# Splitting weight loads of 97 and 105 partitions, and moving the experts' weight preparation to step 0

### Which function is being tuned?

```python
def _L0_ffn_ref(x, router_w, router_b, expert_w, expert_b):
    scores = jnp.einsum('bsh,eh->bse', x, router_w) + router_b
    probs = jax.nn.softmax(scores, axis=-1)
    top_probs, expert_ids = jax.lax.top_k(probs, K)          # K = 2
    y = jnp.einsum('bsh,edh->bsed', x, expert_w) + expert_b
    out_k = jnp.take_along_axis(y, expert_ids[..., None], axis=2)
    w = top_probs / (jnp.sum(top_probs, axis=-1, keepdims=True) + 1e-09)
    out = jnp.einsum('bsk,bskh->bsh', w, out_k)
...
h = _L0_tok_ref(...)                          # embedding
h = h + _L0_attn_ref(_layernorm(h), ...)      # stage B
h = h + _L0_ffn_ref(_layernorm(h), ...)       # stages C (router) and X (experts)
h = h + _L1_attn_ref(_layernorm(h), ...)      # stages N, D
h = h + _L1_ffn_ref(_layernorm(h), ...)       # stages E, O
```

### What does the change do?

The second part of a weight with bias rows is loaded in two transfers, the first with a multiple of 16 partitions (96 of 97 or of 105) and the second with the rest (1 or 9). The loads of the groups "values" and "switch" are issued in step 2 of the SyncE program in place of step 1, behind the frames of clip 2. The experts' and the router's high parts leave ScalarE's step 1; VectorE makes high and low parts of both at the end of its step 0, with a wait for the loads there. The counts of the semaphore `s_high` follow.

```diff
--- before.py
+++ after.py
@@ -237,6 +237,7 @@
 
             return bank[0:rows, 0:2 * n].rearrange("p (t n) -> p t n", t=2)
 
+        ve_high = sem("ve_high")
         s_load = {g: sem(f"s_load_{g}") for g in ("front", "attention", "experts", "values", "switch")}
         s_ones = sem("s_ones")
         s_high = sem("s_high")
@@ -319,7 +320,9 @@
 
             if bias is None:
                 return [(dst[:, :, :], src.rearrange("(t p) n -> p t n", t=2))]
-            return [(dst[:, 0, :], src[0:KA, :]), (dst[0:bias, 1, :], src[KA:KA + bias, :])]
+            even = bias // 16 * 16
+            return [(dst[:, 0, :], src[0:KA, :]), (dst[0:even, 1, :], src[KA:KA + even, :]),
+                    (dst[even:bias, 1, :], src[KA + even:KA + bias, :])]
 
         LOADS = {
             "front": [(ident_sb[:, :], ident), (dft_sb[:, :], dft), (mel_sb[0:2 * BINS, 0:MEL], mel_w),
@@ -337,9 +340,7 @@
         LOADED = {g: 16 * len(loads) for g, loads in LOADS.items()}
 
 
-        SPLITS = {1: [(router_f, router_h, EXPERT_SCALE, True, "experts"),
-                      (expert_f, expert_h, EXPERT_SCALE, True, "experts")],
-                  2: [(wv_f, wv_h, VALUE_SCALE, False, "values"), (qk_f, qk_h, 1.0, False, "attention")],
+        SPLITS = {2: [(wv_f, wv_h, VALUE_SCALE, False, "values"), (qk_f, qk_h, 1.0, False, "attention")],
                   3: [(switch_f, switch_h, 1.0, True, "attention"), (w1_f, w1_h, HIDDEN_SCALE, True, "switch")]}
         OUT_WEIGHTS = 3
 
@@ -363,7 +364,11 @@
                 if first(j, 1):
 
                     sp.wait_ge(s_ones, 1)
-                    for group in ("attention", "experts", "values", "switch"):
+                    for group in ("attention", "experts"):
+                        for dst, src in LOADS[group]:
+                            sp.dma_start(dst, src).then_inc(s_load[group], 16)
+                if first(j, 2):
+                    for group in ("values", "switch"):
                         for dst, src in LOADS[group]:
                             sp.dma_start(dst, src).then_inc(s_load[group], 16)
                 if e is not None:
@@ -1045,6 +1050,13 @@
                                                 ALU.mult, ALU.subtract)
                 last.then_inc(s_split, 1)
 
+            def high_weights(full, parts, scale):
+
+                dve.tensor_scalar(parts[:, 0, :], full[:, 0, :], scale, None, ALU.mult)
+                for p in (0, KB):
+                    dve.tensor_scalar(parts[p:p + KB, 2, :], full[0:KB, 1, :], scale, None, ALU.mult)
+                return dve.tensor_scalar(parts[0:KG, 3, :], full[0:KG, 1, :], scale, None, ALU.mult)
+
             def low_parts(bank, parts):
 
                 dve.tensor_tensor(parts[:, 2, :], bank[:, 0:TOKENS], parts[:, 0, :], ALU.subtract)
@@ -1315,12 +1327,20 @@
                     dve.wait_ge(ve_combined, 8 * x_ + 8)
                     statistics(2, h2[xp], x_, own)
                     own = own + 2
+                if first(j, 0):
+
+                    dve.wait_ge(s_load["experts"], LOADED["experts"])
+                    for full, parts in ((router_f, router_h), (expert_f, expert_h)):
+                        high_weights(full, parts, EXPERT_SCALE).then_inc(ve_high, 1)
+                    for n_, (full, parts) in enumerate(((router_f, router_h), (expert_f, expert_h))):
+                        dve.wait_ge(ve_high, n_ + 1)
+                        low_weights(full, parts, EXPERT_SCALE, True)
                 if isinstance(j, int) and j in SPLITS:
                     for n_, (full, parts, scale, bias, _) in enumerate(SPLITS[j]):
                         dve.wait_ge(s_high, sum(len(SPLITS[i]) for i in SPLITS if i < j) + n_ + 1)
                         low_weights(full, parts, scale, bias)
                 if first(j, OUT_WEIGHTS):
-                    dve.wait_ge(s_high, 7)
+                    dve.wait_ge(s_high, 5)
                     dve.scalar_tensor_tensor(w2_l[:, :, :], w2_sb[:, :, :], OUT_SCALE, w2_h[:, :, :],
                                              ALU.mult, ALU.subtract)
                     dve.scalar_tensor_tensor(b2_h[32:KB2, :], b2_f[32:KB2, :], OUT_SCALE, b2_h[32:KB2, :],
```

### What did one profiled run look like?

How to read it: one execution, slowest core, us unless ns; L and a number is a source line. 1 busy time by engine, 2 the same in 40 slices (tenths; PEclk the granted TensorE clock), 3 DMA queues, 4 the chain that set the end, 5 groups by cost and what they waited for, 6 DMA issues and landing times. The chain is left out here.

```text
span 824.0 us, 19033 instructions
## 1 busy us (share of the span) xinstructions
PE 749.2 (91%) x6292; PEld 665.5 (81%) x6292; DVE 688.5 (84%) x2711; ACT 555.0 (67%) x1348; POOL 316.9 (38%) x664
## 2 busy tenths in 40 slices
PE   4387899999999999999999999999999999998865
PEld 2276788888988888888988888888898888887654
DVE  1278999999999999899999999999999999998641
ACT  4346576777776777677777777676777777756653
POOL 3113444344444334333444434334444434433321
PEclk9999999999999999999999999999999999999995
DMA  3200001100010011110011011110011001000000
GB/s 97 73 2 16 16 16 26 25 23 19 20 26 22 19 26 25 26 25 18 19 25 25 16 25 25 25 27 20 17 24 25 20 22 26 20 20 21 20 15 14
DMA packets 45996, 19.98 MB, mean 24 GB/s; under 512 B 35848, under 2 KB 45440, under 8 KB 45898
## 3 DMA queue, kind: packets, MB, share of 16 engines
q1 hardware_dynamic: 45898, 18.77, 9.4%
HBM read 6.32 MB, written 6.14 MB: 15 GB/s over the span
## 5 line engine op out<-in xcount | busy, mean ns | idle before, releaser
L761 PE MATMUL bank_x<-expert_h,y_s 128*125 128x384 f16 x1024 | 211.8, 329 | 6.6 <-DVE h L1088 6.6
L419 POOL TENSOR_SCALAR var_eps<-moments 125x2 f32<-125x2 f32 x128 | 30.5, 238 | 388.2 <-issue 319.0
L761 PEld LDWEIGHTS bank_x<-expert_h,y_s 128*125 128x125 f16 x1024 | 132.4, 137 | 33.2 <-DVE h L1088 13.1
L1083 DVE SCALAR_TENSOR_TENSOR h<-bank_x,mix_w,h 125x192 f32<-125x192 f32 x256 | 93.9, 407 | 3.4 <-PE bank_x L761 1.7
L423 POOL TENSOR_TENSOR rdev<-var_eps,minus_half 125x2 f32<-125x2 f32 x128 | 91.9, 718 | 10.8 <-POOL var_eps L419 0.2
L1088 DVE SCALAR_TENSOR_TENSOR h<-bank_x,mix_w,h 125x192 f32<-125x192 f32 x256 | 93.9, 408 | 0.0
L1057 DVE BATCH_NORM_STATS2 stats<-h 125x6 f32<-125x192 f32 x256 | 79.4, 352 | 6.7 <-ACT h L632 2.4
L761 PE MATMUL bank_x<-expert_h,y_g 97*125 97x384 f16 x256 | 84.3, 329 | 0.0
L768 PE MATMUL bank_c<-y_s,w_h 128*128 128x250 f16 x512 | 74.9, 275 | 4.1 <-ACT units_h L667 2.7
L768 PEld LDWEIGHTS bank_c<-y_s,w_h 128*128 128x128 f16 x512 | 50.6, 104 | 13.2 <-ACT units_h L667 3.7
L1070 DVE TENSOR_SCALAR y<-h,moments,rdev 125x192 f32<-125x192 f32 x128 | 50.6, 436 | 5.0 <-POOL rdev L423 4.0
(11 more groups left out here) (218 smaller groups left out, 2242.0 us busy)
## 6 DMA issues: line engine op xcount, KB each, us to landing
out<-out_sb SPq DMA_DIRECT2D x32, 187.5 KB
frame_sb<-in_x SPq DMA_DIRECT2D x32, 97.7 KB
xn_t<-xn_tok SPq DMA_TRANSPOSE x64, 2.4
expert_f<-in_expert_w SPq DMA_DIRECT2D x1, 768.0 KB
expert_f<-in_expert_w SPq DMA_DIRECT2D x1, 582.0 KB
w_sb<-in_w SPq DMA_DIRECT2D x1, 384.0 KB
w_f<-in_w SPq DMA_DIRECT2D x1, 256.0 KB
w_f<-in_w SPq DMA_DIRECT2D x1, 210.0 KB
```

The costliest lines, as they stand in the source:

```text
L761: last = pe.matmul(out_ap, a_, w_, start=(n == 0), stop=(n == len(five) - 1))
L1083: dve.scalar_tensor_tensor(h2[xp][:, t, :], bank_x[t][0:T, 0:C], mix_w[xp][:, t, 2 * pair:2 * pair + 1], so_far[:, t, :], ALU.mult, ALU.ad ...
```

### What were the times without the change?

| | before |
|---|---|
| time, median of 3 runs | 824.57 us (824.45 to 824.83) |
| profiled execution's own time | 825.84 us |
| its span | 824.0 us |
| busy: TensorE matmul / VectorE / ScalarE / GpSimd | 749.2 / 688.5 / 555.0 / 316.9 us |
| granted clock of TensorE | 0.987 |
| loads of the experts' weights | 768.0 KB (128 partitions) and 582.0 KB (97 partitions) |
| TensorE's first matmul of step 1 / of step 2 / of step 3 | at 19.84 / 41.59 / 61.85 us |
| VectorE's moments in step 0 end, its next instruction starts | 14.31 us, 25.74 us |
| issue of the experts' two loads ends | 10.0 us |

### Faster or slower?

The kernel now needs 1.3% less time.

| | before | after |
|---|---|---|
| time, median (lowest to highest) | 824.60 us (824.45 to 824.83, 4 runs) | 813.94 us (813.78 to 814.77, 4 runs) |
| ratio to before, 95% interval | | 0.9873 (0.9855 to 0.989) |
| profiled execution's own time / its span | 825.84 / 824.0 us | 813.94 / 812.1 us |
| experts' weights in memory, first use | 37.51 us | 16.30 us |
| VectorE begins step 2 | 47.37 us | 35.18 us |

A forecast was written before the change was run, and what follows sets the result against it. The prediction took the start, where alone the change acts, to be bound by the experts' load; step 2 starting near 36.6 in place of 47.37 us saves 10.8 us: 824.6 - 10.8 = 813.8 us, between 811.0 and 817.0.

The forecast's parts named there:

- The load: Start: 582 KB of the experts' weights, spread over all DMA engines at 266 GB/s, take 2.2 us, landing at 16 to 17 us.
- The weight work on VectorE: End of step 0: four large high parts, two low ones and the router's, 8 to 11.5 us, ending at 25 to 28 us.
- This lateness: VectorE's step 1, where work came at 25.74 us before: late by 0 to 2.5 us, likely 1.
- The upper bound for the high parts: VectorE's weight work: the low parts' 1.76 us as upper bound, about 1 us each if copying is quicker.
- The start of step 2: VectorE's low parts of the tokens start near 36.6 in place of 47.37 us, 10.8 us less.
- transposes and copies: Step 2, from 33 us plus step 1's delay: transposes and ScalarE's copies need 2.6 us before VectorE's low parts.
- Carried through to the end: Steady pipeline after the start: left alone by the change, so what the start loses goes through to the end.
- the sum: Whole kernel: 824.6 - 10.8 = 813.8 us.
- The slower side: Whole kernel: the load is slow for another reason than its 97 partitions; about 836 us, slower given chance 0.05.
- The rival: Load still lands at 37.5 us; VectorE begins step 1 near 48 us, step 2 some 11 us later; slower 0.05.
- Slack of the other weights: Values and switch weights go out a little later but are first needed after their step's other work, with slack.

### Why was the prediction right?

**The main cause, stated outright.** Before the change the experts' weights were loaded partly in one transfer of 97 partitions, which one of the 16 DMA engines carried at 25 to 31 GB/s, so it landed at 37.5 us; step 1 of the pipeline was over by then, and step 2, the first that needs these weights, had to wait for it and for the weights made from it until 47.37 us. The change removes both waits. With the loads divided and nothing else the kernel took 818.73 us (the same chip's before: 825.2 us) and step 2 began at 41.24 us; with the whole change it took 813.94 us and step 2 began at 35.18 us. At the start of step 2 each wait is thus worth 6.1 us, but not at the end: by the start of step 3 (65.22 us before, 58.51 us with the loads divided, 53.46 us with the whole change) the load has brought 6.7 us and the move 5.1 us. In the times the load brought 6.5 us; the move brought 4.1 us, which is 818.73 us against the 814.67 us of a kernel on the same chip that has the move as well and issues the other weights in their old order. Where the move loses about 1 us in step 2 no run shows. With the early weight work and the load undivided the kernel took 833.97 us: the two halves of the change are not independent, the second pays only because of the first.

**The load.** The forecast read from the fall of the rate to 25 GB/s that one or two engines carried the rest, and put the landing at 16 to 17 us. It was 16.30 us, and it was one engine. The stretch that the forecast read as 25 to 90 GB/s also holds slices of 179 and 120 GB/s, in which other weights passed; the expert rows went at 26 GB/s, one at a time. Which property of 97 does it, the forecast left open. It is not that 97 is no multiple of 16: divided as 64 and 33 the weights landed at 17.61 us and the kernel took 814.5 us. Divided as 60 and 37 they landed at 25.10 us and it took 821.93 us. 97 and 37 are prime, 33 is 3 x 11, and this fits a rule by which the number of engines is the largest one up to 16 that divides the partitions evenly. The Trainium skill, page DMA: Bandwidth & Descriptors, section Why a DMA increments its semaphore by 16 and not by 1, states that rule for the outermost dimension of both sides of a transfer, here the partitions (96 or 128 go to 16 engines, 127 to one). By it 33 partitions go to 11 engines and 37 to one. The traces agree: a DMA share of 0.06 to 0.07, and one expert row at a time, while the 97 or the 37 partitions ran alone, and 10 to 12 rows at a time at the end of the 33. So the rule is borne out here at three numbers of partitions, 97, 37 and 33; that a prime number counts and not some other property of 97 and 37 rests on these and on the page.

**The weight work on VectorE.** The forecast said 8 to 11.5 us, from 16 or 17 us on, with an end at 25 to 28 us and step 1 late by about 1 us. This lateness is the term that was mis-sized. The work took 8.5 us and ended at 24.80 us, ahead of the 25.72 us at which step 1 had work for VectorE, so step 1 was not late at all. The forecast's own shortest terms, 16 and 8 us, add up to 24 us, so its 25 us was too high as the lower end. The low parts, 1.75 us each, had been in the trace. The upper bound for the high parts had been taken from them; the two large ones took 0.95 and 0.96 us, near the about 1 us that the forecast allowed for, and the two of 64 partitions 2.65 us together. The Trainium skill, page VectorE: DVE Perf Modes, section The perf-mode tier table (the rule you actually need), lists `tensor_scalar` on float32 in SBUF at twice the rate of `tensor_tensor`, which reads two tensors. The trace agrees in kind: the high parts, a `tensor_scalar`, took 0.95 us for 128 partitions by 1536, and the low parts, which read two tensors, 1.75 us.

**The start of step 2.** Forecast 36.6 us, measured 35.18 us, so 12.2 us were won at this point and not 10.8 us. 1 us of the difference is the lateness that did not come about, 0.4 us are transposes and copies in less than the allowed 2.6 us.

**Carried through to the end.** That nothing behind the start changes holds to within half a microsecond: the lead is 12.19 us in step 2, 11.76 us in step 3, 11.91 us at the last output. That the predicted 813.8 us meets the measured 813.94 us so closely is in part luck: the sum left out 1.4 us at the start, and against it stand 0.4 us lost in step 2 and executions of the same kernel that differ among themselves by about a microsecond (the one of before that was profiled lay 1.2 us above its median).

**The slower side.** The rival was a load that still lands at 37.5 us, with a time of 836 us. Loading the 97 partitions in one transfer again is that case: VectorE stood still for 23.20 us, and the kernel took 833.97 us. The mechanism was the one described, but its sizes were too high: VectorE began step 1 at 45.27 us in place of about 48 us, because the high parts are quicker than the bound, and step 2 began 7.4 us later than before the change in place of some 11 us.

**Slack of the other weights.** The later issue of the values' and switch weights was said to cost nothing. With their old order put back the kernel took 814.67 us (ratio to before 0.9852 to 0.9885, which covers the changed kernel's 0.9873), and step 2 began at 35.21 us in place of 35.18 us.

### What carries over to other kernels?

Look at the DMA share beside the rate: 0.06 for microseconds on end, with a load pending, is one engine of 16 at work, and the remedy lies in the number of partitions of the transfer (here 96 and 1 in place of 97 brought the landing from 37.5 to 16.3 us), not in its size or its place. Whether a number of partitions is a slow one is to be tried: 33 were quick, 37 slow. When a load that opens a pipeline is late, a wait at its consumer can also be a wait of the queue behind it, so read what was issued behind the slow one. Work moved ahead into an engine's idle time is free only if its input is there: the same move was worth 4.1 us behind the quick load and cost 8.8 us behind the slow one.

### What did the runs show of the hardware?

- **Number of partitions and engines.** 33 partitions of 6 KB landed at 17.6 us, 37 at 25.1 us, 97 at 37.5 us; the kernels of the first two differ besides only in the other part of the same load, 64 or 60 partitions. The last 37 rows went one at a time; of the load with 33, 10 to 12 rows ran at a time toward its end. This was the surprise of the study.
- **One slow transfer holds the issue of later ones.** The issue of the values' weights right behind the 97 partitions took 7.30 us, and behind 96 and 1 it took 0.40 us. The issue of a clip's frames in that place took 7.21 us in the kernel with the early weight work and the load undivided, and 0.28 us in the changed kernel.
- **GpSimd and VectorE side by side.** Both were slower where they overlapped, in two kernels, and not in three where they didn't; no run isolates it. Two high parts of 64 partitions took 2.65 us after the change and 1.91 us in the kernel with 64 and 33 partitions, where they ran 1.8 us later. In the changed kernel an addition on GpSimd ran beside them and took 1.31 us; it took 0.93 us where VectorE's large parts came later. (With the order of the issues put back, also with the overlap, 2.65 and 1.45 us; with 60 and 37 partitions, and with the load undivided, without it, 1.91 and 0.93 us.) Busy DMA engines alone don't do it: with the loads divided and nothing else the same addition, at 17.24 us beside a DMA share of 1.06, took 0.92 us. GpSimd's timeline after, and with 64 and 33 partitions:

```profile
17.24 1.31 POOL L464 TENSOR_TENSOR h<-h,y 125x384 f32<-125x384 f32 x1 [1.10 <-ACT y L683]
```

```profile
17.26 0.93 POOL L464 TENSOR_TENSOR h<-h,y 125x384 f32<-125x384 f32 x1 [1.10 <-ACT y L683]
```

- **TensorE's clock.** In the kernel after, a stretch of step 2 ran at a granted clock of 0.50, which is 1.2 GHz; TensorE had been idle for 2.65 us at the end of step 1 just before. Columns: stretch, length, busy time and instructions of TensorE's matmuls and weight loads, VectorE, ScalarE, GpSimd, granted clock, DMA share, GB/s.

```profile
32.00:41.40 9.40, 8.79 (x38) 7.16 (x37) 4.13 (x20) 3.97 (x12) 0.51 (x1) 0.50 0.01 3
55.60:59.20 3.60, 3.60 (x16) 3.07 (x15) 2.95 (x16) 2.17 (x8) 0.20 (x1) 0.53 0.00 0
```

The same part of step 2 in the kernel before, where TensorE had been idle for 12.78 us ahead of step 2, and two rows of its matmuls of the experts:

```profile
49.40:54.40 5.00, 5.00 (x19) 4.10 (x19) 3.58 (x20) 0.68 (x4) 0.00 (x0) 1.00 0.02 5
```

```profile
49.42 1.52 PE L761 MATMUL bank_x<-expert_h,y_s 128*125 128x384 f16 x4
...
54.58 0.84 PE L761 MATMUL bank_x<-expert_h,y_s 128*125 128x384 f16 x4
```

Its granted clock reads 1.00, which is 2.4 GHz, but its first four matmuls of the experts took 1.52 us, as long as after at 0.50, and four of the same kind 0.84 us from 54.58 us on. So the granted clock alone would suggest a difference between the two traces that these durations don't show. In the second stretch, from 55.6 us on in step 3, the clock fell while TensorE was at work; the lead over the kernel before is 11.76 us ahead of it and 11.77 us behind it, so it cost nothing that these marks show.
